# FFN statistics, normalising and routing placed in the attention's late steps, and the next layer's keys in its fill

### What is the reference?

```python
x = x + _L0_xcond_ref(ctx, _layernorm(x), ...)      # windowed attention
x = x + _L0_ffn_ref(_layernorm(x), ...)             # per item, two of 8 experts, then a norm
x = x + _L1_xcond_ref(_layernorm(x), ctx, ctx, tau, delta, ...)   # 16 heads, 77 keys per item
x = x + _L1_ffn_ref(_layernorm(x), ...)             # blocks of 32 scaled and rounded to FP6, one linear
x = x + _L2_xcond_ref(_layernorm(x), ctx, ctx, tau, delta, ...)
x = x + _L2_ffn_ref(_layernorm(x), ...)             # per token, two of 8 gated experts
x = x + _L3_xcond_ref(_layernorm(x), ctx, ctx, tau, delta, ...)
x = x + _L3_ffn_ref(_layernorm(x), ...)             # per token, one of 4 experts

def _layernorm(x, axis=-1, eps=1e-05):
    m = jnp.mean(x, axis=axis, keepdims=True)
    v = jnp.var(x, axis=axis, keepdims=True)
    return (x - m) / jnp.sqrt(v + eps)

def _L1_xcond_ref(q, k, v, tau, delta, Wq, bq, Wk, bk, Wv, bv, Wo, bo):
    ...                       # q, k, v: linear with bias, split into 16 heads of 8
    scores = jnp.einsum('blhe,bshe->bhls', qh, kh)
    scores = scores * tau[:, None, None, :] + delta[:, None, None, :]
    a = jax.nn.softmax(scale * scores, axis=-1)
    out = jnp.einsum('bhls,bshd->blhd', a, vh).reshape(B, L, D)
    return out @ Wo.T + bo
```

### What does the change do?

FFN statistics: each of the three feed-forward layers takes the statistics of one item per attention step (`vector_in_step`, item t - 6) for its first two or three groups, instead of whole groups after the last step. GpSimd takes their standard deviations and normalises the first group (quantized layer) or the first two (gated and last layer) in steps 11 to 17. TensorE's and ScalarE's routing work of these groups starts two steps earlier, and VectorE's constants of layers 2 and 3 move into the fill. The attention's own statistics of items 8 to 15 are taken one per step. Keys and values of layers 2 and 3 move from the feed-forward layer into the fill of the attention ahead (`ahead`, banks 4 and 5). In the routed layer moments come before normalising, and ScalarE's wait for `b1_ready` comes later. In the last layer the remaining standard deviation follows the second group's scatters.

The helper `Norm` and the function `attention`:

```diff
+        self.gather_moments(order, p, ins)
...
+    def take_stats(self, p, k, x):
+        return self.nc.vector.bn_stats(self.stats[:, p, k, :], x)
...
+    def gather_moments(self, order, p, ins):
...
+        ahead = L < 3
+        keys, b_tau = Keys(nc, ctx, f"at{L}", r, r.bank[4:6]) if ahead else None, b_heads[:, 0:NB]
+        tau_psum, tau_made = sem("tau_psum"), sem("tau_made")
...
+        def chunks(t):
...
+            if not ahead:
+                return ()
+            return [c for c in ((0, 1) if t == FIRST else (t - FIRST + 1,)) if c < Keys.CHUNKS]
...
                         after(pool, scores_psum, n - 1)
                         p_.tensor_tensor(k_wide[n % 2][:, :, :], spread(kT[:, n, :], 1, Q4), spread(r.mask4[:, :], 2, S),
                                          ALU.mult).then_inc(k_wide_ready, 1)
-                    if t == NB + 1:
-                        following.gpsimd_in_drain(pool)
+                    following.gpsimd_in_step(pool, t)
                     n = t - 2
                     if valid(n):
                         after(pool, heads_psum, n - 1)
...
                         order.link(v.tensor_reduce(total[:, :], exps[n % EB][:, :, :], AX, ALU.add))
                         v.reciprocal(rtotal[n % 2][:, :], total[:, :]).then_inc(rtotal_ready, 1)
                     n = t + 5
-                    if valid(n) and n % G == 0:
+                    if n in (0, G):
                         moments(n // G)
+                    n = t + 9
+                    if 2 * G <= n < NB:
+                        last = norm.take_stats((n // G) % 2, n % G, r.x[:, n, :])
+                        if n % G == G - 1:
+                            after(dve, xn_ready, 4 * (n // G - 1))
+                            norm.gather_moments(order, (n // G) % 2, last)
+                    if t == -1:
+                        following.vector_in_fill(dve)
+                    following.vector_in_step(dve, t)
+                    if ahead and t == FIRST + 2:
+                        dve.wait_ge(tau_psum, 1)
+                        v.tensor_tensor(r.tau_bq[:, Keys.PLACE[L + 1], :], b_tau, r.tau[:, :], ALU.mult).then_inc(tau_made, 1)
+                if ahead:
+                    dve.wait_ge(tau_made, 1)
                 following.vector(dve)
             @block.scalar
...
+                    if t >= NB:
+                        following.scalar_past_front(act, t - NB)
+                    for c in chunks(t):
+                        keys.scalar(act, L + 1, c, c)
...
+                    if ahead and t == FIRST:
+                        keys.tensor_tau(L + 1, b_tau).then_inc(tau_psum, 1)
+                    if ahead and m == 0:
+                        pe.wait_ge(keys.taken, Keys.CHUNKS)
+                        pe.wait_ge(tau_made, 1)
...
+                    for c in chunks(t):
+                        keys.tensor(pe, L + 1, c, c)
...
-                    if t > NB:
+                    if t >= NB - 1:
```

The routed layer (`Routed`):

```diff
         def x_added(self, dve, n):
             if n == 0:
                 self.order.link(nc.vector.memset(mean_of[:, :], 1.0 / T))
-            else:
+            self.moments(n)
+            if n > 0:
                 self.normalise(dve, n - 1)
-            self.moments(n)
         def vector(self, dve):
             v = nc.vector
...
-            act.wait_ge(b1_ready, 1)
...
                     after(act, hidden_psum, K * (n - 1))
                     s.activation(xnT[p][:, :], b_xnT[:, 0:T], ACT.Copy).then_inc(xnT_ready, 1)
                 n, p = t + 1, (u + 1) % 2
+                if isinstance(t, int) and n == 0:
+                    act.wait_ge(b1_ready, 1)
                 if valid(n):
                     after(act, out_psum, n - 1)
```

The quantized layer (`Quantized`):

```diff
-    keys, b_tau = Keys(nc, ctx, "ql", r, r.bank[4:7]), r.bank[3][:, 0:NB]
-    tau_psum, tau_made = sem("tau_psum"), sem("tau_made")
...
+        def __init__(self):
+            self.order = Chain(nc.vector, order_s, sem("settled"))
...
+        def vector_in_step(self, dve, t):
...
+            n = t - 6
+            if 0 <= n < 2 * G:
+                x_final(dve, n)
+                last = norm.take_stats(n // G, n % G, r.x[:, n, :])
+                if n % G == G - 1:
+                    norm.gather_moments(self.order, n // G, last)
+        def gpsimd_in_step(self, pool, t):
+            if t in (11, 14):
+                n = (t - 11) // 3
+                norm.take_rstd(pool, n, n)
+            if t in (12, 13):
+                pool.wait_ge(norm.rstd_ready, 1)
+                for k in range(2 * (t - 12), 2 * (t - 12) + 2):
+                    last = norm.apply_one(0, k, tokens[0][:, k, :], r.x[:, k, :])
+                if t == 13:
+                    last.then_inc(normalised, 1)
...
-            for n in range(NG):
+            for n in range(2, NG):
...
-            order = Chain(nc.vector, order_s, sem("settled"))
+            order = self.order
...
-            moments(0)
-            moments(1)
...
-                dve.wait_ge(norm.rstd_ready, n + 1)
-                after(dve, xdT_psum, n - 1)
-                norm.apply(n % 2, [tokens[n % 2][:, k, :] for k in range(G)], [r.x[:, n * G + k, :] for k in range(G)]).then_inc(normalised, 1)
+                if n > 0:
+                    dve.wait_ge(norm.rstd_ready, n + 1)
+                    after(dve, xdT_psum, n - 1)
+                    norm.apply(n % 2, [tokens[n % 2][:, k, :] for k in range(G)], [r.x[:, n * G + k, :] for k in range(G)]).then_inc(normalised, 1)
...
-            dve.wait_ge(tau_psum, 1)
-            v.tensor_tensor(r.tau_bq[:, Keys.PLACE[2], :], b_tau, r.tau[:, :], ALU.mult).then_inc(tau_made, 1)
...
-            dve.wait_ge(tau_made, 1)
...
-            for c in range(Keys.CHUNKS):
-                keys.scalar(act, 2, c, c)
...
-            keys.tensor_tau(2, b_tau).then_inc(tau_psum, 1)
-            for c in range(Keys.CHUNKS):
-                keys.tensor(pe, 2, c, c)
```

The gated layer (`Gated`):

```diff
             for i in range(NG):
                 sp.wait_ge(pairs_loaded[i], 16)
-        def gpsimd_in_drain(self, pool):
-            for i in range(NG - 1):
+        def vector_in_step(self, dve, t):
+            n = t - 6
+            if 0 <= n < 3 * G:
+                x_final(dve, n)
+                last = norm.take_stats(n // G, n % G, r.x[:, n, :])
+                if n % G == G - 1:
+                    norm.gather_moments(self.order, n // G, last)
+        def gpsimd_in_step(self, pool, t):
+            if t in (11, 14, 17):
+                i = (t - 11) // 3
                 norm.take_rstd(pool, i, i)
+            if t in (12, 13, 15, 16):
+                i, k = (0, 2 * (t - 12)) if t < 14 else (1, 2 * (t - 15))
+                pool.wait_ge(norm.rstd_ready, i + 1)
+                for k in range(k, k + 2):
+                    n = i * G + k
+                    last = norm.apply_one(i, k, sort.rows[:, n, 0:D], r.x[:, n, :])
+                if k == G - 1:
+                    last.then_inc(xn_ready, 1)
         def gpsimd(self, pool):
             g_ = nc.gpsimd
...
-            moments(0)
-            moments(1)
-            moments(2)
-            normalise(0)
-            normalise(1)
...
-            link(v.tensor_tensor(r.tau_bq[:, Keys.PLACE[3], :], b_tau, r.tau[:, :], ALU.mult))
...
-            if step == 2:
-                self.take_xnT(act, 0)
-            if step == 3:
-                self.take_xnT(act, 1)
+            if step < 3:
+                self.take_xnT(act, step)
...
+        def scalar_past_front(self, act, step):
+            if step in (1, 2):
+                self.take_exps(act, step - 1)
...
             sort.rank(nc.tensor, b_rank, i).then_inc(rank_psum, 1)
         def tensor_in_drain(self, pe, step):
-            if step == 1:
+            if step == -1:
                 scores_done(pe)
                 pe.wait_ge(r.big_loads, 16 * BIG_LOADS)
                 self.turn_xn(pe, 0)
+            if step in (0, 1):
+                self.logit(pe, step)
+                self.turn_xn(pe, step + 1)
+            if step == 1:
+                self.rank(pe, 0)
             if step == 2:
-                self.logit(pe, 0)
-                self.turn_xn(pe, 1)
+                self.logit(pe, 2)
+                self.rank(pe, 1)
         def tensor(self, pe):
             m = nc.tensor
...
-            self.logit(pe, 1)
-            self.turn_xn(pe, 2)
-            self.rank(pe, 0)
-            self.logit(pe, 2)
-            self.rank(pe, 1)
...
-            keys.tensor_tau(3, b_tau)
...
-            for c in range(Keys.CHUNKS):
-                keys.tensor(pe, 3, c, c)
-            pe.wait_ge(keys.taken, Keys.CHUNKS)
```

The last layer (`Switch`), where `vector_in_step`, `gpsimd_in_step` and ScalarE's `take_xnT` change as in `Gated`:

```diff
+        def __init__(self):
+            self.order = Chain(nc.vector, order_s, sem("settled"))
...
+        def vector_in_fill(self, dve):
+            v, link = nc.vector, self.order.link
+            v.memset(logits[:, :, :], -3.0e38)
+            v.tensor_scalar(sort.rows[:, :, 2 * D], r.iota128[:, 0:NB], float(T), r.lane[:, 0:1], ALU.mult, ALU.add)
```

(84 more changed lines are left out.)

10 lines of the change are left out of this document (3 added, 7 removed).

### What did one profiled run look like?

How to read it: one execution, slowest core, us unless ns; L and a number is a source line. 1 busy time by engine, 2 the same in 40 slices (tenths; PEclk the granted TensorE clock), 3 DMA queues, 4 the chain that set the end, 5 groups by cost and what they waited for, 6 DMA issues and landing times. The chain is left out here.

```text
span 730.0 us, 15878 instructions
## 1 busy us (share of the span) xinstructions
PE 544.7 (75%) x5293; PEld 447.7 (61%) x5294; DVE 490.8 (67%) x1317; ACT 367.0 (50%) x926; POOL 390.5 (53%) x496
## 2 busy tenths in 40 slices
PE   1795899837999953379998266999704899972795
PEld 1685898824777742257776254888602677762695
DVE  4975666659998797599886560555455998965132
ACT  2352655424888620268885032655403788840363
POOL 5714233357786410588753773466616887537143
PEclk9887899965999985579999578999955899995698
DMA  4195000079950000993000112222130000012231
GB/s 140 39 335 178 1 1 0 1 121 173 172 93 2 2 0 0 214 237 74 2 2 1 42 52 55 70 77 76 37 115 0 2 17 2 29 32 100 68 98 35
DMA packets 58021, 49.20 MB, mean 67 GB/s; under 512 B 5256, under 2 KB 52046, under 8 KB 57947
## 3 DMA queue, kind: packets, MB, share of 16 engines
q1 hardware_dynamic: 53262, 39.81, 24.8%
q0 software_dynamic: 3872, 7.40, 3.0%
q10 hardware_dynamic: 816, 1.07, 0.5%
HBM read 20.19 MB, written 28.13 MB: 66 GB/s over the span
## 5 line engine op out<-in xcount | busy, mean ns | idle before, releaser
L906 POOL TENSOR_TENSOR at_exps<-at_exps,at_rtotal 128x1232 f32<-128x1232 f32 x48 | 107.9, 2247 | 59.0 <-DVE at_rtotal L962 59.0
L975 ACT ACTIVATE at_pT<-banks 77x512 f32<-77x512 f32 x192 | 103.6, 590 | 20.9 <-PE banks L1025 20.9
L1025 PE MATMUL banks<-ident,at_exps 128*77 128x128 f32 x768 | 104.8, 281 | 0.4
L1025 PEld LDWEIGHTS banks<-ident,at_exps 128*77 128x77 f32 x768 | 89.1, 152 | 10.1 <-issue 10.1
L948 DVE TENSOR_REDUCE at_mx<-banks 128x16 f32<-128x1232 f32 x48 | 67.7, 1410 | 23.0 <-PE banks L1057 22.8
L954 DVE TENSOR_TENSOR at_exps<-banks,at_mx 128x616 f32<-128x616 f32 x96 | 72.2, 794 | 12.5 <-PE banks L1025 11.8
L961 DVE TENSOR_REDUCE at_total<-at_exps 128x16 f32<-128x1232 f32 x48 | 68.4, 1425 | 1.6 <-ACT at_exps L996 1.6
L1054 PE MATMUL banks<-at_k_wide,at_qT 32*128 32x308 f32 x384 | 46.3, 556 | 28.5 <-DVE at_exps L954 26.4
L996 ACT ACTIVATE at_exps<-at_exps 128x616 f32<-128x616 f32 x96 | 64.0, 709 | 6.2 <-DVE at_exps L954 6.0
L1579 POOL DMA_INDIRECT gf_y_rows<-gf_y,gf_target x46 | 45.2, 983 | 40.3 <-DVE gf_y L1699 27.1
L1032 PE MATMUL banks<-at_pT,at_v_wide 77*32 77x128 f32 x1536 | 62.1, 280 | 0.0
(11 more groups left out here) (397 smaller groups left out, 1358.5 us busy)
## 6 DMA issues: line engine op xcount, KB each, us to landing
gf_scratch<-blank SPq DMA_DIRECT2D x19, 520.0 KB, 12.5
sf_scratch<-blank SPq DMA_DIRECT2D x9, 1028.0 KB, 18.1
gf_rows<-gf_scratch SPq DMA_DIRECT2D x23, 130.0 KB, 2.2
sf_rows<-sf_scratch SPq DMA_DIRECT2D x19, 128.5 KB, 2.1
raw_L_W<-in_L_ffn_W SPq DMA_DIRECT2D x1, 2048.0 KB, 9.6
L_W<-in_L_ffn_W SPq DMA_DIRECT2D x2, 1024.0 KB, 13.2
at_exps<-gf_y_rows SPq DMA_DIRECT2D x4, 512.0 KB, 5.6
L_We<-in_L_ffn_We SPq DMA_DIRECT2D x1, 1024.0 KB, 6.4
```

Source lines behind the costliest of these rows:

```text
L906: p_.tensor_tensor(e[:, :, :], e[:, :, :], spread(rtotal[n % 2][:, :], 2, S), ALU.mult).then_inc(probs_ready, 1)
L975: s.activation(pT[:, Q4 * k:Q4 * k + Q4, :], b_pT[k % 2][0:S, :], ACT.Copy).then_inc(pT_ready, 1)
L1025: last = m_.transpose(b_pT[k % 2][0:S, T * i:T * i + T], exps[n % EB][:, Q4 * k + i, :], r.ident[:, :])
```

### How fast was the old version?

| | |
|---|---|
| median of 3 runs | 729.03 us (728.95 to 732.57) |
| profiled execution: its time, its span | 731.63 us, 730.0 us |
| busy: PE, PEld | 544.7 us (75%), 447.7 us (61%) |
| busy: VectorE (DVE), ScalarE (ACT), GpSimd (POOL) | 490.8 us (67%), 367.0 us (50%), 390.5 us (53%) |
| probability product, L906, GpSimd | 48 of 2247 ns |
| score maximum, L948, VectorE | 48 of 1410 ns |
| differences, L954, VectorE | 96 of 794 ns |
| sums, L961, VectorE | 48 of 1425 ns |
| scatters of the gated layer, L435, GpSimd | 32 of 973 ns |
| scatters of the last layer, L435, GpSimd | 16 of 985 ns |

### Faster or slower?

The kernel now needs 1.3% less time.

The changed kernel took 720.98 us (median of 4 runs, 717.41 to 728.24) beside 730.46 us for the kernel before. The ratio is 0.9873, with a 95% interval of 0.9845 to 0.9901: some 9 us less. (One of these four runs, 728.24, and one of the four of the kernel with routing put back, 1752.24, were in a slow state and are left out of the ratios.) The profiled execution took 721.21 us, its span is 719.5 us, and its mean granted TensorE clock 0.861 (before 0.854).

The account below looks back on a forecast made before the run. At four joints (attention fills, late steps, early feed-forward), the end of VectorE's softmax and then a serial chain set the time. 7 + 10 + 7.5 + 2.5 + 3 - 4 - 3 = 23 us gained: 706 us, between 698 and 715.

Parts of the forecast that it names:

- the two scatter trains: Gated and last layer: earlier routing brings the first scatters 10 us forward; 10 us gained in the gated, 7.5 in the last.
- the last layer would gain 7.5 us: Last layer: first scatter 10 us earlier, but the fourth group's routing makes the train wait 2 to 3 us.
- two normalisations on GpSimd: Gated layer, between last reciprocal and first scatter positions: two at 791 ns remain, within some 10.5 us left there.
- That the scatters stay one train: Gated layer: scatters behind the first positions are one train on GpSimd, so the 10 us gained ahead carry through.
- The quantized layer: After its attention: scales start near 241.2 instead of 248.4, 7 us gained, the four rounds behind staying serial.
- The small terms: Rough estimates without a row: gains of 2.5 and 3 us, against costs of 2 us per fill and 3 us.
- The routed layer's two edits: First layer: later bias wait and reordered moments give 2.5 us.
- The statistics in VectorE's steps: Feed-forward statistics in nearly full VectorE attention steps cost 3 us in all.
- own statistics spread over steps: The attention's own statistics, spread over steps, gain about 3 us over three attentions.
- Key chunks: Key chunks moved into two attention fills cost 2 us each.
- The forecast's other side: Attentions: VectorE and GpSimd work lengthens 32 steps by 0.7 us, each fill by 4, ending at 736; slower 0.03.

### Why was the prediction wrong?

The kernel became faster, as forecast, but by 9 us instead of 23: 720.98 us against 706, outside the range of 698 to 715.

**The step that failed is the one on the two scatter trains**, GpSimd's scatters of the four groups one behind the other. It said that in the gated layer the time from the attention's last reciprocal (the end of its softmax on VectorE) to the first scatter positions would shrink from 20.8 us to 10.5, that the scatters behind are one train, "so 10 us are gained", and that the last layer would gain 7.5 us in the same way. From the last reciprocal to the last scatter the gated layer took 62.16 us before and 62.91 after, the last layer 38.71 and 38.35. The 17.5 us forecast came to -0.4. In the gated layer the first positions came only 3.1 us nearer to the reciprocal (17.7 us behind it), and the train behind them took 3.8 us longer; in the last layer the first scatter came 4.3 us nearer instead of 10, and the train took 4.0 us longer instead of 2 to 3.

**The main cause is TensorE's wait for the second group in each drain, and the clock it lost in that wait.** The forecast counted two normalisations on GpSimd as 1.6 us of the way to the positions, and put what hangs on them elsewhere at nothing. But GpSimd does them behind its probability products, and TensorE, which works in program order, has the transposes of those rows ahead of the attention's own work. It stood for 1.82 us in the gated layer and 1.80 in the last, and not the routing alone but the whole drain stood with it. Behind the wait the granted clock was 0.50 (1.2 GHz) for 12.6 us in the gated layer, where it had been 1.00 (2.4 GHz) with TensorE busy all the time; eight transposes took 1.91 us instead of 1.04. At half clock 12.5 busy us hold 6.3 us of work at full clock (an estimate from these two numbers). The drain, from the last reciprocal to ScalarE's last write of x, grew from 16.6 to 26.2 us in the gated layer and from 16.5 to 21.5 in the last, and so the fourth group was late.

Two runs show it. With the second group normalised on VectorE instead of GpSimd, and the rest as changed, TensorE did not wait, the clock stayed at 1.00, the trains took 55.0 and 34.8 us, and the kernel took 707.64 us (ratio to the kernel before 0.9701, 0.9666 to 0.9735): some 12 us less than the change as it was made. That this is close to the 706 us forecast is luck: the trains then gain 11.0 us and not 17.5, and the rest more than its 5.5. With the wait left in place and filled with transposes that compute nothing, the clock stayed at 1.00 (in the gated layer until some 4 us before the drain's end) and the trains were 5.0 and 1.6 us shorter; the kernel took 716.38 us (ratio 0.9839, its interval overlapping the changed kernel's). So of the 7.9 us by which the gated layer's train is shorter with the second group on VectorE, the clock is 5.0; the other 2.9 hold the wait of 1.8 us and what GpSimd's freed time gave, which no run separates.

**That the scatters stay one train was a second mistake, for another reason in each layer.** In the gated layer the time from first to last scatter grew from 40.9 to 44.7 us. GpSimd stood 3.7 us of that before the fourth group's moments (its means and variances), since its program takes their standard deviation after the first group's scatters, and the second group's stand behind it. Taken one group later, with all else as changed, the scatters were one train of 40.9 us again, the last came 3.8 us earlier, and the kernel took 715.78 us (ratio 0.9797, 0.9765 to 0.9829). So the fourth group as such did not limit this layer; the place of one instruction in GpSimd's program did. In the last layer, whose groups have four scatters and not eight, that place was already the later one, and there the fourth group does limit: its rows are final only when the attention's last item is, 10.6 us lie between its moments (647.90) and its positions (658.52), and GpSimd waits 4.12 us ahead of its scatters; 2 to 3 were forecast. With the second group on VectorE the first scatters come 9.5 and 7.9 us nearer to the reciprocal, as the 10 and 10 forecast nearly had it, and the train gives 2.4 and 4.0 us back: 7.1 and 3.9 us gained, not 10 and 7.5. (The forecast called 673.33 the last landing; it is where the last scatter's transfer starts. The sum does not use it.)

**The quantized layer was read rightly.** 7 us were forecast because the scales could follow the reciprocal; they do, 0.17 us behind it instead of 7.56. VectorE gave 1.8 us back at once (its next instruction took 2.01 us; below), and the layer is 5.6 us shorter. Put into the kernel before alone, with the keys where they were, this part gained 3.1 us (1.6 to 4.5), and its trace 4.0 us in that layer; 1.5 us were then lost to TensorE's key chunks. Moving the keys to the fill is thus a part of the gain here and not only the cost that was forecast.

**The small terms came out near the forecast or better.** The routed layer's two edits alone gained 3.0 us (1.2 to 4.7; 2.5 forecast); its trace has 2.5 of them where the moments now come ahead of the normalising. The statistics in VectorE's steps were to cost 3 us, and own statistics spread over steps to gain 3. From first maximum to last reciprocal attentions 1, 2 and 3 changed by -2.6, -0.7 and +1.5 us. The same program of attention 1 took 79.0 to 81.4 us in five traces, so no cost stands out, and no gain can be called shown. Key chunks were to cost 2 us in each of two fills; the fill ahead of attention 2 grew by 1.4 us, that ahead of attention 1 by 0.2. All that lies outside the two trains was forecast at 5.5 us and is 10.9 in the trace, of which 1.7 are there at the first addition to x, ahead of the change.

The forecast's other side, 32 longer steps that end at 736 us, did not happen: the loss came in two drains of some 20 us, not in the steps.

That early routing of the two layers was worth nothing net has its own witness: with that part put back and the rest of the change kept, the ratio to the kernel before was 0.9831 (0.9791 to 0.9871), which its interval does not tell from the changed kernel's 0.9845 to 0.9901. What stays open: with the second group on VectorE, GpSimd still stands 2.4 us before the fourth group's moments in the gated layer, and both edits together, that one and the standard deviation one group later, were not run; and no run tried to shorten the fourth group's route in the last layer, where 4 us remain.

### What carries over to other kernels?

When work is moved ahead of a drain, follow it to the engine that takes it up in program order: a hand-over that is 1.8 us late stops everything that stands behind it on that engine, not only the moved work. Where that engine is TensorE at full clock, price the wait with the clock behind it (here a hand-over that left a wait of 1.8 us was worth 7.9 us in one train and 3.5 in another when it was moved). And when three of four groups are moved earlier, look at what the fourth still waits for, and at what stands behind that wait in program order: in one train it was 3.7 us for one misplaced instruction, in the other 4.1 us for the fourth group's own route.

### What did the runs show of the hardware?

TensorE's clock fell after a short stop. In the changed kernel TensorE was busy for all of 28.0 us at a granted clock of 1.00, waited 1.82 us, and then had 0.50 for 12.6 us although it was busy for 12.5 of them; the last layer's wait of 1.80 us was followed by a mean of 0.58 over 4.1 us. The run with the gated layer's standard deviation later repeats it: 0.50 over 12.5 us behind a wait of 1.81, 0.62 over 4.1 us behind one of 1.79. With the same time filled by transposes of no use the clock was 1.00 over the 13.0 us from the fillers on. Not every stop did this: in the kernel before, stops of 1.40 and 1.27 us in the two drains left it at 1.00. So idle slots of TensorE ahead of a serial stretch can be worth filling. The Trainium skill, "TensorE: Matmul & The Clock Gate", Part 1 (What's actually happening), says that a clock gate sets TensorE's rate by how busy it has lately been and that it knows two states, 1.2 and 2.4 GHz. The trace agrees: 0.50 and 1.00 are the levels in these stretches, and a value between can be a mean over both: within the last layer's 4.1 us it is 0.50 from 632.0 to 634.0, and from 635.0 on it is 1.00 again.

A tiny VectorE instruction can take the length of a GpSimd one. In the quantized layer VectorE's scaling of 16 columns (L156) took 2.01 us; in the later rounds of the same layer it takes 0.17. It began while GpSimd's probability product ran, and ended with it (236.57 and 236.54); in the five other traces in which the scales come right behind the reciprocal it took 2.01 or 2.02 us as well. VectorE and GpSimd rows of the changed kernel:

```profile
234.29 2.25 POOL L934 TENSOR_TENSOR at_exps<-at_exps,at_rtotal 128x1232 f32<-128x1232 f32 x1
234.56 2.01 DVE L156 TENSOR_SCALAR ql_act_scale<-ql_act_scale 128x16 f32<-128x16 f32 x1
```

The reduction ahead of it (L155, from 233.89) ran beside this product and the one before it, and took 0.63 us all the same. With the second group on VectorE its four normalisations took 3.43 us beside a product, where four take 1.1 us elsewhere, and that kernel was still the fastest of all. The Trainium skill, "SBUF — State Buffer", Who interferes with whom, says that VectorE and GpSimd share a pair of ports, that one of them holds it for a whole instruction while the other blocks, and that a scalar-operand instruction of VectorE can need the pair while a reduction does not. The trace agrees, with 2.01 us against 0.17 and the reduction's 0.63.
